# A graph transformer layer in one pipeline: attention and feed-forward interleaved, one logit product, transposes by DMA

### Which function is being tuned?

```python
# x: (64, 128, 256), adj: (64, 128, 128), 8 heads of 32, feed-forward width 1024
normed = _layernorm(hidden, g1, b1)
q, k, v = (normed @ W + b for each of q, k, v)              # split in heads
logits = einsum('bhnd,bhmd->bhnm', q, k) / sqrt(Hd) + (2.0 * adj - 1.0)
weights = softmax(logits, axis=-1) * (0.25 + 0.75 * adj)
weights = weights / maximum(weights.sum(-1, keepdims=True), 1e-06)
hidden = hidden + einsum('bhnm,bhmd->bhnd', weights, v) @ Wo + bo
h2 = _layernorm(hidden, g2, b2)
out = hidden + gelu(h2 @ Wf1 + bf1) @ Wf2 + bf2
```

### What was edited?

- The two phases become one pipeline of 19 slots. In slot s TensorE does, for each of four graphs of unit s: subtract the maximum, a quarter of the second feed-forward product of unit s-3, the logits of the next graph, the product with the values of the graph two back; then the first feed-forward product of unit s-2 between the query and key products of unit s+2.
- The logits are made once, queries on partitions, in one PSUM tensor of 1024 columns. VectorE takes the maximum from it, two matmuls add its negative to the same tensor, and ScalarE takes one exponential. The next graph's logits wait for that exponential.
- The row total of the exponentials (for the guard) is a VectorE reduction; the ones column stays.
- The weights (high and low f16 parts) are turned by DMA before the product with the values: two DMA transposes for each graph. The normalised inputs of both layer norms and the attended values are turned by DMA too. The adjacency needs no transpose.
- Low parts of the weights, of the normalised input and of the attended values are made by GpSimd.
- The hidden state lies in a ring of 7 units; all loops are unrolled.

```diff
@@ SyncE: stacking and transposes
-            def transposed(w):
...
+            def transpose_part(b, part, ready):
+                sp.wait_ge(ready, b + 1)
+                if part == 0 and b >= 2:
+                    sp.wait_ge(mixed_done, b - 1)
+                sp.dma_start_transpose(parts_T[:, b % 2, part, :].rearrange("p (h q) -> p h q", q=P),
+                                       parts[:, b % 2, part, :]).then_inc(parts_T_loaded[b % 2], 16)
...
+            for s in range(SLOTS):
+                for j in range(U):
+                    b = s * U + j
+                    if j == 0 and unit_runs(s + 1):
+                        stack_up(s + 1, 1)
+                    if j == 2 and unit_runs(s - 3):
+                        store(s - 3, 0)
+                    if unit_runs(s):
+                        transpose_part(b, 0, p_hi_ready)
+                    if j == 1 and unit_runs(s - 2):
+                        transpose_norm(2, s - 2)
+                    if unit_runs(s):
+                        transpose_part(b, 1, p_lo_ready)
+                    if j == 2 and unit_runs(s + 2):
+                        transpose_norm(1, s + 2)
+                    if j == 2 and unit_runs(s - 1):
+                        transpose_att(s * 2 - 1)
+                    if j == 3 and unit_runs(s + 2):
+                        load_adj(s + 2)
+                    if j == 3 and unit_runs(s + 3):
+                        load_x(s + 3)
+                    if j == 3 and unit_runs(s - 3):
+                        store(s - 3, 1)
+                if unit_runs(s):
+                    transpose_att(s * 2)
+                if unit_runs(s + 2):
+                    stack_up(s + 2, 0)
@@ ScalarE
-            def guard(b, s):
...
+            for s in range(SLOTS):
                 for j in range(U):
...
+                    b = s * U + j
+                    if unit_runs(s):
+                        exponent(b)
+                    if j == 0 and unit_runs(s - 2):
+                        normalise(2, s - 2)
+                        norm_part(ln[2, s - 2])
+                    if j == 1 and unit_runs(s + 1):
+                        adjacency(s + 1)
+                    if j == 3 and unit_runs(s + 1):
+                        adjacency_rest(s + 1)
+                    if unit_runs(s):
+                        part_of_p(b)
+                    if j == 1 and unit_runs(s + 2):
+                        normalise(1, s + 2)
+                        norm_part(ln[1, s + 2])
+                    if j in (1, 2) and unit_runs(s + 1):
+                        val_part(s + 1, j - 1)
+                    if j == 2 and unit_runs(s - 1):
+                        att_part(s * 2 - 1)
+                for i in range(4):
+                    if unit_runs(s - 2):
+                        gelu(s - 2, 2 * i)
+                        gelu_part(s - 2, 2 * i)
+                        gelu(s - 2, 2 * i + 1)
+                        gelu_part(s - 2, 2 * i + 1)
+                    if i == 0 and unit_runs(s):
+                        att_part(s * 2)
+                    if unit_runs(s + 2):
+                        qk_part(s + 2, i)
@@ TensorE
-            def rough_logits(u, j, par):
...
+            def logits(b):
+                u, j = divmod(b, U)
...
+                if b > 0:
+                    pe.wait_ge(exp_ready, b)
+                tok = slice(j * P, (j + 1) * P)
+                for c in range(DC):
+                    pe.matmul(by_head(c), two_ident[:, :],
+                              adj_hi[u % 2][:, j, :].unsqueeze(1).to_broadcast([P, HC, P]), start=True, stop=False)
+                    for r in range(HC):
+                        head = c * HC + r
+                        mm = pe.matmul(logit[:, head * P:(head + 1) * P], stack[0:3 * HD, u % 2, 0, c, r, tok],
+                                       stack[0:3 * HD, u % 2, 1, c, r, tok], start=False, stop=(r == HC - 1))
+                mm.then_inc(logit_done, 1)
+
+            def shift_product(b):
+                pe.wait_ge(shift_ready, b + 1)
+                for c in range(DC):
+                    mm = pe.matmul(by_head(c), ident_bf[:, :],
+                                   shift[:, c * HC:(c + 1) * HC].unsqueeze(2).to_broadcast([P, HC, P]),
+                                   start=False, stop=True, skip_group_check=True)
+                mm.then_inc(shifted, 1)
+
+            def mix_values(b):
+                u, j = divmod(b, U)
+                pe.wait_ge(parts_T_loaded[b % 2], 32 * (b // 2 + 1))
...
+            for s in range(SLOTS):
                 for j in range(U):
...
+                    b = s * U + j
+                    if unit_runs(s):
+                        shift_product(b)
+                    if unit_runs(s - 3):
+                        ff2(s - 3, j)
+                    if b + 1 < B:
+                        logits(b + 1)
+                    if 0 <= b - 2 < B:
+                        mix_values(b - 2)
+                    if j == 1 and unit_runs(s - 1):
+                        project(s * 2 - 2)
...
+                        val_product(s + 1, j - 1)
+                    if j == 3 and unit_runs(s - 1):
+                        project(s * 2 - 1)
+                for i in range(4):
+                    if unit_runs(s - 2):
+                        for f in (2 * i, 2 * i + 1):
...
+                            ff1(s - 2, f)
+                    if unit_runs(s + 2):
...
+                        qk_product(s + 2, i)
@@ VectorE
+            def maximum(b):
+                dve.wait_ge(logit_done, b + 1)
+                dve.tensor_reduce(shift[:, :], logit[:, :].rearrange("p (h k) -> p h k", k=P), AX.X, ALU.max,
+                                  negate=True).then_inc(shift_ready, 1)
+
+            def row_total(b):
+                dve.wait_ge(exp_ready, b + 1)
+                dve.tensor_reduce(total[:, b % U, :], e32[:, :].rearrange("p (h k) -> p h k", k=P), AX.X, ALU.add)\
+                    .then_inc(total_ready, 1)
...
+            for s in range(SLOTS):
                 for j in range(U):
...
+                    b = s * U + j
+                    if unit_runs(s):
+                        weighted(b)
+                        row_total(b)
+                    if j == 2 and unit_runs(s - 1):
+                        residual(s * 2 - 2)
+                    if j == 0 and unit_runs(s + 2):
+                        stats(1, s + 2)
+                    if b + 1 < B:
                         maximum(b + 1)
...
+                    if j == 0 and unit_runs(s + 2):
+                        aggregate(ln[1, s + 2])
+                    if 0 <= b - 2 < B:
+                        denominator(b - 2)
+                        reciprocal(b - 2)
+                        attended(b - 2)
+                    if j == 1 and unit_runs(s - 3):
+                        finish(s - 3, 0)
+                    if j in (1, 2) and unit_runs(s + 1):
+                        val_part(s + 1, j - 1)
+                    if j == 3 and unit_runs(s - 3):
+                        finish(s - 3, 1)
```

More of the change, by code:

```diff
@@ L59, in gnn_layer @@
     EXP_SCALE = 1.0 / (WS * WS)
-    assert N == P and T == 512 and UNITS % 2 == 0
+    W1 = H * P
+    assert N == P and T == 512 and UNITS >= 8
+    ln_order = [(1, 0), (1, 1)]
+    for s in range(SLOTS):
+        if 0 <= s - 2 < UNITS:
+            ln_order.append((2, s - 2))
+        if s + 2 < UNITS:
+            ln_order.append((1, s + 2))
+    ln = {key: n for n, key in enumerate(ln_order)}
     ctx = ExitStack()
@@ L137, in gnn_layer @@
[L137 to L145, removed]
+        e32 = sb("e32", [P, W1])
@@ new lines, in gnn_layer @@
+        p32 = [sb(f"p32_{p}", [P, W1]) for p in range(2)]
+        parts = sb("parts", [P, 2, 2, W1], F16)
+        parts_T = sb("parts_T", [P, 2, 2, W1], F16)
+        total = sb("total", [P, U, H])
+        denom, recip = sb("denom", [P, H]), sb("recip", [P, H])
+        att = [sb(f"att{p}", [P, 2 * D]) for p in range(2)]
+        a16 = sb("a16", [P, 2, 2 * D], F16)
+        aT = sb("aT", [P, 2, 2, DC, P], F16)
+        h32 = sb("h32", [P, 4, T])
+        h = sb("h", [P, 2, FC, T], F16)
+        h_hi, h_lo = h[:, 0, :, :], h[:, 1, :, :]
@@ new lines, in gnn_layer @@
+        raw = parts[:, :, :, :].rearrange("p a b w -> p (a b w)").bitcast(F32)[:, 0:4 * DC * D]\
+            .rearrange("p (w c n) -> p w c n", w=4, c=DC)
+        raw_f = h[:, :, :, :].rearrange("p a f t -> p (a f t)").bitcast(F32)
+        raw_f1 = raw_f[:, 0:DC * FF].rearrange("p (c n) -> p c n", c=DC)
+        raw_f2 = raw_f[:, DC * FF:DC * FF + FC * D].rearrange("p (c n) -> p c n", c=FC)
+        front = [bank(f"front{k}") for k in range(3)]
+        logit = ctx.enter_context(nc.psum_tensor("logit", [P, W1], F32))
@@ L146, in gnn_layer @@
         mixed = bank("mixed")
+        ffo = bank("ffo")
         back = bank("back")
-        hbank = [rough[:, 0:512], rough[:, 512:1024], logit[:, 0:512], logit[:, 512:1024]]
-        obank = [mixed, back]
-        x_loaded = sem("x_loaded")
```

(224 more changed lines are left out.)

922 lines of the change are left out of this document (258 added, 664 removed).

### What did one profiled run look like?

One profiled execution on the slowest core, in us unless ns is written; L12 is line 12 of the kernel. 1 busy time (PEld: TensorE's weight loads), 2 busy tenths in 40 slices (PEclk: granted clock), 3 DMA queues, 4 the chain that ended last, 5 costly groups with the idle time before them and its releaser, 6 DMA issues.

```text
span 773.1 us, 20489 instructions
## 1 busy us (share of the span) xinstructions
PE 735.4 (95%) x7612; PEld 541.9 (70%) x7612; DVE 570.2 (74%) x1038; ACT 556.3 (72%) x830; POOL 291.5 (38%) x250
## 2 busy tenths in 40 slices
PE   5789999999999999999997999999999999999998
PEld 4557778778787788777886566666666666666665
DVE  4678988998989998899997775665655566555532
ACT  4678898889988899888996865555566656655543
POOL 1435556745466454764555132222221121122200
PEclk9789999999999999999999999999999999999999
DMA  8443343333433334333330022222122121122220
GB/s 237 108 109 80 102 114 93 97 85 95 119 88 96 86 96 122 81 96 88 76 84 2 2 56 54 54 54 53 42 54 53 42 54 44 37 54 54 54 55 27
DMA packets 93533, 57.98 MB, mean 75 GB/s; under 512 B 41664, under 2 KB 93248, under 8 KB 93504
## 3 DMA queue, kind: packets, MB, share of 16 engines
q1 hardware_dynamic: 92416, 56.54, 28.4%
q10 hardware_dynamic: 1088, 1.05, 0.4%
HBM read 16.13 MB, written 8.39 MB: 32 GB/s over the span
## 4 chain that ended last, share of the span: by engine, by line
PE 81%; DVE 8%; ACT 5%; issue 4%; DMA 1%; DVEq 1%; SPq 0%; ACTq 0%
PE front L648 16%; PE rough L648 10%; PE back L843 10%; PE mixed L843 7%; PE logit L648 6%; PE back L648 6%; PE mixed L648 5%; PE logit L727 4%; PE logit L723 3%; PE rough L705 3%; PE logit L718 3%; DVE bn L901 3%; PE back L758 2%; PE front L655 2%; PE mixed L747 1%
## 5 line engine op out<-in xcount | busy, mean ns | idle before, releaser
L1124 DVE TENSOR_TENSOR stack<-stack 128x512 f16<-128x512 f32 x128 | 88.2, 691 | 75.1 <-ACT stack L598 73.4
L387 POOL TENSOR_TENSOR scratch<-scratch 128x1024 f16<-128x1024 f32 x48 | 102.2, 2130 | 60.0 <-ACT scratch L505 59.3
L994 DVE TENSOR_TENSOR scratch<-scratch,weight 128x1024 f32<-128x1024 f32 x64 | 82.2, 1285 | 34.6 <-ACT scratch L516 30.7
L439 ACT ACTIVATE nrm<-hid,offset,rstd 128x256 f32 (+1 forms) x128 | 69.5, 592 | 48.3 <-POOL offset L362 48.3
L595 ACT ACTIVATE stack<-rough,bias_folded 128x512 f32<-128x512 f32 x64 | 43.8, 684 | 83.7 <-PE rough L648 83.7
L843 PE MATMUL mixed<-wf_hi,stack 128*128 128x256 f16 x512 | 89.0, 273 | 0.8
L843 PE MATMUL back<-wf_hi,stack 128*128 128x256 f16 x512 | 86.5, 273 | 0.0
L356 POOL TENSOR_TENSOR minus_mean<-mv,minus_one 128x4 f32<-128x4 f32 x32 | 6.3, 198 | 210.7 <-DVE mv L907 210.7
L505 ACT ACTIVATE scratch<-scratch 128x1024 f16<-128x1024 f32 x64 | 67.5, 1055 | 24.3 <-DVE scratch L994 24.3
L598 ACT ACTIVATE stack<-stack 128x512 f16<-128x512 f32 x128 | 80.6, 630 | 4.1
L516 ACT ACTIVATE scratch<-logit 128x1024 f32<-128x1024 f32 x64 | 65.5, 1024 | 22.4 <-PE logit L727 22.3
(11 more groups left out here) (137 smaller groups left out, 2076.4 us busy)
## 6 DMA issues: line engine op xcount, KB each, us to landing
stack<-qT SPq DMA_DIRECT2D x192, 64.0 KB, 2.0
stack<-kT SPq DMA_DIRECT2D x192, 64.0 KB, 2.0
hid<-in_x SPq DMA_DIRECT2D x16, 512.0 KB, 3.5
out<-hid SPq DMA_DIRECT2D x32, 256.0 KB, 2.1
adj_sb<-in_adj SPq DMA_DIRECT2D x16, 256.0 KB, 3.1
scratch<-in_L_gnn_Wf SPq DMA_DIRECT2D x2, 1024.0 KB, 8.4
scratch<-in_L_gnn_Wq ACTq DMA_DIRECT2D x1, 256.0 KB, 4.2
scratch<-in_L_gnn_Wk ACTq DMA_DIRECT2D x1, 256.0 KB, 6.1
```

Of the source, the lines that this page charges most:

```text
L387: pool.tensor_tensor(p_lo[j % 2], p32[j % 2], p_hi[j % 2], ALU.subtract).then_inc(p_lo_ready, 1)
L439: ins = act.activation(nrm[:, j, :], hid[:, bass.ds(u * U + j, 1), :].rearrange("p a n -> p (a n)"), ACT.Identity, bias=offset[:, j:j + 1] ...
L994: dve.tensor_tensor(p32[j % 2].rearrange("p (h q) -> p h q", q=P), e32[j % 2].rearrange("p (h q) -> p h q", q=P), graph(weight[par], j), A ...
L1124: dve.tensor_tensor(h_lo[:, f, :], h32[:, f % 4, :], h_hi[:, f, :], ALU.subtract)\
```

### How long did it take before?

| | before |
|---|---|
| median of three runs | 774.63 us |
| the profiled execution's own time | 774.95 us |
| its span | 773.1 us |
| TensorE (PE) busy | 735.4 us, 95% |
| VectorE (DVE) busy | 570.2 us, 74% |
| ScalarE (ACT) busy | 556.3 us, 72% |
| GpSimd (POOL) busy | 291.5 us, 38% |
| attention, 60 to 400 us: PE, DVE, ACT, POOL busy | 330.7, 308.9, 305.5, 197.6 us of 340 |
| feed-forward, 440 to 740 us: PE, DVE, ACT, POOL busy | 298.7, 182.3, 174.0, 60.4 us of 300 |
| DMA share in these two stretches | 0.36 and 0.20 |

### What did the forecast say?

The prediction took a ring of waits through one logit bank, plus the SyncE queue, as the limit: fourteen slots 640 us, setup 42, opening 58, closing 58, sum 798, given as 795 us, range 730 to 855.

### What happened to the run time?

The edit cost 23.1% of the run time.

The kernel after takes 954.62 us (median of four runs, 953.35 to 955.22); before, measured beside it, 775.32 us. The ratio is 1.231 (95% interval 1.229 to 1.233): 179 us slower, and outside the forecast range of 730 to 855 us.

The account below looks back on a forecast made before the run.

Parts of the forecast that it names:

- What TensorE sheds: TensorE loses rough logits, guard row and 20 transposes: 4.8 us per unit, 77 us in all; about 700 us if still limit.
- The ring through the one logit bank: Per graph, shift, exponential, weighting, row total, next maximum, next shift: 5.9 us against 4.5 us of TensorE work without projection or values.
- the way in which it could be wrong: Ring hides behind the second feed-forward product and transposes land in time: slots of 40 us, kernel near 715 us.
- The turned tiles: SyncE queue: 16 transposes and 24 stacking copies, some 35 us a slot; second attended pair lands about 2 us late.
- Length of the slot: 28 us for four graphs plus 15.6 us feed-forward and query-key stretch, 44 us; with the SyncE queue 46 us.
- Setup and the opening: Before the fourteen full slots: setup 42 us, two opening slots without feed-forward 58 us.
- The three closing slots: Pipeline's end, after the fourteen slots of 46 us: 58 us.

### Why the prediction failed

The direction was right (0.62 for slower) and the time was not: 795 us forecast, 954.6 measured. The direction came right in part by luck, since the brake that the forecast named as the main one is worth little. The main cause of the measured outcome is two waits, once in each slot, for tiles that the DMA turns (transposes), and the half clock behind them. With a second tile for the normalised input and the projection of a slot's second pair of graphs 2.6 us later in TensorE's order, and nothing else changed, the kernel took 843.9 us: 111 of the 179 us, in a kernel that still does every transpose by DMA. In slots 2 to 13 TensorE's idle time fell from 12.2 to 6.0 us a slot, and its busy time, for the same matmuls at a granted clock of 0.93 and not 0.90, from 44.1 to 41.9 us: 102 of the 111 us.

- **What TensorE sheds.** The forecast took 4.8 us of matmuls from the 44 us that a unit's attention and feed-forward keep TensorE busy. This step held in the main. Before, TensorE was busy 44.8 us a unit (23.8 of 24.4 us in the attention, 21.0 of 21.1 us in the feed-forward, clock 1.00); after, with both waits dealt with and the row statistics behind the maximum, 41.4 us in slots 3 to 13, at a clock of 0.98. It was worth nothing because TensorE was no longer the limit: in the kernel as changed it was busy 44.7 us in these slots, part of it at half clock, and idle 11.3 us.
- **The ring through the one logit bank.** A graph's maximum, its subtraction, the exponential, the weighting and the row total follow one another, because the next graph's logits need the same PSUM tensor. The forecast made this ring the main brake, at 5.9 us a graph. This step failed. VectorE gave up 0.93 us in each of 64 graphs with a shortened row total, 60 us in all, and the kernel got 8 us shorter. The second feed-forward product, 2.6 us inside each graph, and the other products hide most of the ring; at the head of a slot it shows as one wait of 3.3 us for the maximum. That is what the forecast had named as the way in which it could be wrong, but with the conclusion that the slot would then be short.
- **The turned tiles.** The forecast had the second pair of attended values land 2 us late, once a slot. This is the term that was mis-sized. TensorE waited 3.7 us for them on average (3.98 us in the slot shown); the queue that issues the transposes and copies was busy with them for some 41 us in that slot where 35 was forecast. And the forecast left out the shared tile altogether: both layer norms put their f16 input in one tile, ScalarE's copy for the first norm waited 4.6 us for the second norm's transposes, and the exponential that TensorE needed stood behind that copy. A tile for each norm alone took the kernel to 903.3 us, 51 us down; the later projection on top of it, another 59 us down.
- **Length of the slot.** 46 us forecast, 56.4 measured; 47.9 us once both waits were dealt with. The sum had no term for the wait for the exponential, nor for what follows from a wait: in the slot shown, TensorE's clock fell to 1.2 GHz behind each of three idle stretches of 2.9 to 4 us, and 256-column matmuls started 213 ns apart and not 110. That the granted clock would not stay near 1 was in no term of the forecast.
- **Activation tables.** Not in the forecast. Exponentials and Gelus alternate slot by slot, so ScalarE loads a table twice a slot, 28 loads of 1.28 us in all; the kernel before kept them in separate phases and loaded only twice. With Identity in place of Gelu the kernel of 843.9 us took 822.3 us, 22 us less; the wait for a slot's first maximum became 1.2 us shorter in slots 3 to 13, which is 13 of them. The Trainium skill (ScalarE: Activation LUTs, What ACT_TABLE_LOAD costs) gives 1283 ns for the load and states more, with a drain, for the whole switch. The trace agrees on the 1283 ns and shows no drain: the operation ahead ends at 415.72, the load runs from 415.73 to 417.01, and the exponential starts at 417.03.
- **Setup and the opening.** 42 and 58 us were forecast, 58 and 76.5 us measured: 35 us short, and no run tests why. The trace shows the first logits waiting 10.3 us for the stacked keys, and a granted clock of 0.73 in the two opening slots, where TensorE is busy 49 of the 76.5 us. The three closing slots and the two before them took 140.9 us, less than the 150 us that the forecast gives them.
- **How much is the transposes' own slowness.** Plain copies of the same bytes in their place, which leave the tiles unturned, took 880.3 us in one run, 74 us less. So slow transposes are part of the same cause; but with all of them kept, a second tile and a later projection gained more than that.

What is left, in the kernel of 843.9 us against 773 to 778 before: 13 us of later start, 12 slots at 2.4 us (29 us), and the opening and closing slots. The pipeline over both phases has nothing to win back for these as long as its slot is not well below 45.5 us; in the best variant with the whole computation (833.8 us, with the row statistics behind the slot's first maximum) it is 47.1 us. Whether the ring then is the limit was not tested, nor was the effect of the transposes on the stacking copies in the same queue.

### What carries over to other kernels?

Work that moved from TensorE to a DMA queue cost latency and a place in an order here, more than time on an engine: follow the turned tile from its producer through the queue to its first reader, and ask what else stands behind each wait on the way, on every engine in order. A buffer that two stages share makes one wait for the other even where their data have nothing to do with each other. When phases with different activation tables are interleaved, and when TensorE goes idle for some microseconds, price the table loads and the slower clock as terms of their own.

### What did the runs show of the hardware?

- VectorE operations with two inputs in SBUF and GpSimd's work on large tiles hold each other up; VectorE's row total, with one input, is not touched. In the kernel after, VectorE:

```profile
418.18 1.22 DVE L834 TENSOR_TENSOR p<-e,weight 128x1024 f32<-128x1024 f32 x1 [1.68 <-ACT e L473]
...
424.80 2.62 DVE L834 TENSOR_TENSOR p<-e,weight 128x1024 f32<-128x1024 f32 x1 [0.80 <-ACT e L473]
```

  and GpSimd at the same time as the second:

```profile
424.20 2.13 POOL L349 TENSOR_TENSOR n<-nrm,n 128x1024 f16<-128x1024 f32 x1
```

  The same weighting took 1.22 and 2.62 us. In the run of 843.9 us (a tile for each norm, the later projection) two low parts of the feed-forward took 3.96 us together while GpSimd added a bias row and made the next weights, where two cost 1.38 us alone; their mean over the kernel rose from 691 ns before to 813 after and 1022 ns in that run, so the more tightly packed kernel pays more of it. The Trainium skill (SBUF — State Buffer, Terms) describes a port pair that VectorE and GpSimd hold in turn, the loser blocked; the rows agree. It can go the other way round: in that run a weighting at 446.82 took its 1.23 us, and GpSimd's low part of the attended values beside it (446.86) took 2.21 us, where it took 1.14 us when it came first (399.34, and the weighting beside it 1.93). All 64 row totals (one input) took 1.20 to 1.21 us, nine of them beside a large GpSimd operation.
- Two DMA transposes of the half-size tile took 4.37 us to issue at 446.92, when four full ones had been issued in the 6 us before; two took 2.52 us at 461.22, when the queue had been quiet. The issue time of a transpose was not a constant.
